# Reordering GpSimd's low parts and the head loads around the first batch boundary of a decoder layer

## The edit

- `LOW_STEP`: in every batch GpSimd subtracts the low part of the first pair of attended units after the scaling of step 22, where it was after that of step 23.
- `WO_LOW_STEPS`: the subtraction of Wo's block 5 goes from step 22 of batch 0 to step 1 of batch 1, behind that step's scaling. The others stay where they were.
- The rotary low part of item 10 goes from step 23 of batch 0 to step 0 of batch 1.
- `v_slot`: the values of the first two batches rotate through six buffers too, where they had four.
- SyncE's `store_item(10)` goes behind the loads of units 2 and 3 of batch 1.

```diff
-        LOW_STEP = {23: (0, 0), 0: (1, 1), 2: (1, 2), 6: (1, 3)}
+        LOW_STEP = {22: (0, 0), 0: (1, 1), 2: (1, 2), 6: (1, 3)}
         WO_STEPS = {(0, 12): 2, (0, 14): 3, (0, 18): 0, (0, 19): 1, (0, 20): 4, (0, 21): 5, (1, 5): 6, (1, 7): 7}
+        WO_LOW_STEPS = {(0, 13): 2, (0, 15): 3, (0, 19): 0, (0, 20): 1, (0, 21): 4, (1, 1): 5}
...
         def v_slot(n):
 
-            return n % SLOTS if n < KVH * ALONE else (n - KVH * ALONE) % V_SLOTS
+            return n % V_SLOTS
...
             load_unit(1, 1)
-            store_item(10)
 
             def stage2_batch(b, age, last):
 
                 load_unit(b, 2)
                 load_unit(b, 3)
                 if age == 1:
+                    store_item(10)
                     store_item(11)
...
                     scale_probs(b, k)
                     if k in LOW_STEP and LOW_STEP[k][0] <= age:
                         att_low(b - LOW_STEP[k][0], LOW_STEP[k][1])
-                    if age == 0 and k >= 7 and k % 2 == 1:
+                    if age == 0 and 7 <= k < SUB - 1 and k % 2 == 1:
                         rope_low(item_pair((k - 3) // 2))
-                    if age == 0 and (0, k - 1) in WO_STEPS:
-                        kt = WO_STEPS[0, k - 1]
+                    if age == 1 and k == 0:
+                        rope_low(item_pair(10))
+                    if (age, k) in WO_LOW_STEPS:
+                        kt = WO_LOW_STEPS[age, k]
                         pool.wait_ge(wo_hi_ready, WO_TURN[kt] + 1)
                         nc.gpsimd.tensor_tensor(wo_lo[:, kt, :], wo_in[:, kt, :], wo_hi[:, kt, :].bitcast(F32), ALU.subtract)\
                             .then_inc(wo_lo_ready, 1)
```

## The program it belongs to

```python
# x: (8, 256, 1024) f32; 32 heads of 32, 8 key/value heads
qkv = x @ w_qkv
xq, xk = _apply_rope(xq), _apply_rope(xk)
scores = jnp.einsum('bhsd,bhtd->bhst', xq, keys) * scale
scores = jnp.where(causal, scores, -jnp.inf)
probs = jax.nn.softmax(scores, axis=-1)
out = jnp.einsum('bhst,bhtd->bhsd', probs, values)
x = _layernorm(x + out.reshape(bs, seq, 1024) @ w_o)
# then cross-attention and the feed-forward, each with its layer norm
```

## Baseline

| what | value |
|---|---|
| median of 3 | 1255.69 us |
| the profiled execution's own time | 1253.97 us |
| its span in the trace | 1252.2 us |
| TensorE matmul busy | 1223.8 us (98%) |
| VectorE busy | 860.5 us (69%) |
| GpSimd busy | 615.8 us (49%) |
| ScalarE busy | 580.7 us (46%) |
| mean granted TensorE clock | 0.996 |
| chain that ended last | PE 85%, DVE 6%, POOL 2%, DMA 2%, SPq 2% |
| `wo_hi`,`att_hi` matmul, 256 of them | mean 409 ns |
| scaling of probabilities on GpSimd, 192 of them | 206.9 us busy, mean 1079 ns |

### Profiler output for the unedited kernel

One profiled execution on the slowest core, in us unless ns is written; L12 is line 12 of the kernel. 1 busy time (PEld: TensorE's weight loads), 2 busy tenths in 40 slices (PEclk: granted clock), 3 DMA queues, 4 the chain that ended last, 5 costly groups with the idle time before them and its releaser, 6 DMA issues.

```text
span 1252.2 us, 23604 instructions
## 1 busy us (share of the span) xinstructions
PE 1223.8 (98%) x8134; PEld 1039.8 (83%) x8134; DVE 860.5 (69%) x2486; ACT 580.7 (46%) x1659; POOL 615.8 (49%) x520
## 2 busy tenths in 40 slices
PE   8999999999999999999999999999999999899997
PEld 6888889998788888888877887888888888788886
DVE  7999989565878888788776974353453625866564
ACT  5131213546778877877860222342342524632322
POOL 3522112358766776766750000454456454975552
PEclk9999999999999999999999999999999999999999
DMA  8254435364765445435533113327142454633221
GB/s 288 70 199 137 158 120 203 120 187 135 224 186 153 131 119 152 136 108 149 148 117 109 52 37 120 133 68 269 68 166 103 145 192 152 218 138 114 89 80 68
DMA packets 130870, 174.12 MB, mean 139 GB/s; under 512 B 36672, under 2 KB 91968, under 8 KB 130112
## 3 DMA queue, kind: packets, MB, share of 16 engines
q1 hardware_dynamic: 130752, 172.62, 42.9%
HBM read 115.94 MB, written 56.62 MB: 138 GB/s over the span
## 4 chain that ended last, share of the span: by engine, by line
PE 85%; DVE 6%; POOL 2%; DMA 2%; SPq 2%; ACT 1%; issue 1%; POOLq 0%; DVEq 0%; ACTq 0%
PE bank L994 13%; PE bank L801 12%; PE bank L803 12%; PE bank L802 12%; PE bank L929 6%; PE bank L887 5%; PE bank L914 4%; PE bank L1234 4%; PE bank L1236 4%; PE bank L1235 4%; PE bank L959 2%; PE bank L852 2%; DMA vv<-v_scr 1%; PE bank L810 1%; PE bank L963 1%
## 5 line engine op out<-in xcount | busy, mean ns | idle before, releaser
L2210 POOL TENSOR_TENSOR prob<-prob,rinv 128x512 f32<-128x512 f32 x192 | 206.9, 1079 | 144.3 <-DVE rinv L1789 143.6
L1356 ACT ACTIVATE prob<-bank,nmax 128x256 f32<-128x256 f32 (+1 forms) x512 | 212.0, 430 | 73.6 <-DVE nmax L1781 72.7
L1781 DVE CUSTOM_DVE_ANT_0 bank<-bank,mask 128x256 f32<-128x256 f32 (+1 forms) x512 | 170.3, 384 | 39.0 <-issue 30.0
L929 PE MATMUL bank<-ident,prob 128*128 128x128 f32 x768 | 115.4, 273 | 1.2 <-ACT probT L1286 0.6
L929 PEld LDWEIGHTS bank<-ident,prob 128*128 128x128 f32 x768 | 94.7, 141 | 25.0 <-POOL prob L2210 2.6
L1356 ACT ACTIVATION_READ_ACCUMULATOR prob<-bank,nmax 128x1 f32 x512 | 109.7, 214 | 0.0
L994 PE MATMUL bank<-wo_hi,att_hi 128*128 128x512 f32 x256 | 104.7, 409 | 4.7 <-issue 4.7
L1942 DVE SCALAR_TENSOR_TENSOR k_lo<-bank,bA,k_hi 128x512 fp32r<-128x512 f32 x32 | 24.0, 751 | 120.6 <-ACT k_hi L1489 119.2
L914 PE MATMUL bank<-k,q 96*128 96x256 f32 (+1 forms) x512 | 103.7, 304 | 1.9 <-DMA vv<-v_scr 1.9
L994 PE MATMUL bank<-wo_hi,att_lo 128*128 128x512 f32 x256 | 101.6, 397 | 0.0
L801 PE MATMUL bank<-xc_hi,w_hi 128*128 128x512 f32 x240 | 94.8, 395 | 6.9 <-DVE xc_lo L1644 6.8
(11 more groups left out here) (222 smaller groups left out, 3295.5 us busy)
## 6 DMA issues: line engine op xcount, KB each, us to landing
q<-qk_scr SPq DMA_DIRECT2D x192, 128.0 KB, 2.9
x_st<-x_scr SPq DMA_DIRECT2D x32, 512.0 KB, 4.0
qk_scr<-rot SPq DMA_DIRECT2D x60, 256.0 KB, 2.6
xc_in<-x_cols SPq DMA_DIRECT2D x32, 256.0 KB, 4.8
y<-x SPq DMA_DIRECT2D x16, 512.0 KB, 4.4
x_scr<-y SPq DMA_DIRECT2D x16, 512.0 KB, 3.0
cx_in<-ctx_in SPq DMA_DIRECT2D x16, 512.0 KB, 5.1
x_scr<-x_st SPq DMA_DIRECT2D x16, 512.0 KB, 2.9
```

What stands on the lines that cost most here:

```text
L929: mm = nc.tensor.transpose(tb[:, at * P:(at + 1) * P], prob[:, k % 4, c:c + P], ident[:, :])
L1356: mm = nc.scalar.activation(prob[:, k % 4, i * keys:(i + 1) * keys], SBANK[pos][:, i * keys:(i + 1) * keys], ACT.Exp, bias=nmax[:, k % 4, ...
L1781: mm = nc.vector.tensor_tensor_reduce(part, part, mask[:, 2 * P - keys:2 * P], 1.0, BIGGEST, ALU.add, ALU.min, nmax[:, k % 4, i:i + 1])
L2210: nc.gpsimd.tensor_tensor(pr, pr, rinv[:, k % 4, 0:n].unsqueeze(2).to_broadcast([P, n, keys]), ALU.mult)\
```

## Forecast, written ahead of the run

TensorE was taken to bound stage 2. Gains of 2.56, 1.3 and 0.73 us, together 4.6 us at most, less 0.6 us of new waits, gave net 4.0 us and 1251.7 us, range 1249.6 to 1254.3 us.

## On the chip

New time over old: 0.9968, so close to no change.

The changed kernel takes 1250.80 us (median of 6, 1249.63 to 1253.44) beside 1255.93 us for the kernel before (median of 6): ratio 0.9968, 95% interval 0.9955 to 0.9981. The profiled executions give a smaller difference, 1250.87 against 1253.97 us. A second comparison of the same two kernels gave 1251.01 (median of 11) against 1254.37 us (median of 23), ratio 0.9973 (0.9965 to 0.9982).

The account below looks back on a forecast made before the run.

Parts of the forecast that it names:

- The first low part earlier on GpSimd: First batch boundary: attended low part begun at 304.24 ends at about 305.5, removing TensorE's idle 2.56 us.
- Kept, as later batches are bound by TensorE: After the first boundary: the net 4.0 us lies on TensorE's own path and survives to the end.
- The wait put against the gain, 0.6 us for scaled probabilities: Batch 1, steps 0 and 1: moved Wo and rotary parts among the scalings cost TensorE 0.6 us of new waits.
- The fall of the clock: Behind the first boundary's gap: granted clock 0.83 against 1.00; without the gap no fall, worth 1.3 us.
- The load wait of 0.73 us: At 318.86: loads of unit 3 no longer wait for the store of item 10, removing 0.73 us.
- The later batches I count as zero: Later batches: the low part's step to 22 gains nothing, with GpSimd busy 32.69 of 46 us.
- The way to a slower kernel that was feared: Seven batches: slack too short, last scaling delayed 1.27 us each, giving 1260.6 us; chance of slower by over 0.2%: 0.04.

Follow-up runs that it names:

- the loads' part alone: The kernel before with only the six value buffers and the store of item 10 behind two loads; 1255.09 against 1254.08 us, ratio 1.0001.

## Review

### Why the total came out right and the account of it did not

The prediction was 1251.7 us with a range of 1249.6 to 1254.3 and 0.75 for faster; the kernel takes 1250.8 us, 0.32% less than before (0.19 to 0.45%), and 0.27% less in a second comparison (0.18 to 0.35%). The main cause that it gave, a 2.56 us wait at the first batch boundary taken out and kept, is not what makes the kernel faster. Below, "1.71 us ahead at 640 us" means that TensorE started the same matmul, which the kernel before starts at 640 us, 1.71 us earlier.

**Main cause.** Two gains of like size. First, at each of five later batch boundaries TensorE had waited 0.42 us for the first attended low part; one scaling earlier on GpSimd leaves 0.18 us at the next low part instead. With this edit alone TensorE was level with the kernel before at 370 us (0.03 us behind) and 1.71 us ahead at 640 us. Second, with the changed loads TensorE no longer loses in batch 1 what it gains there: its waits for loads from 325 to 370 us, 1.2 us in the kernel before, fall to none in one trace and 0.3 us in another. (It gains 2.6 and 1.9 us in that stretch; most of the rest stands in the traces as shorter transposes of probabilities.) With GpSimd's new order but the old loads TensorE was level at 370 us (0.04 us behind); with both it was 1.18 us ahead in one trace and 1.93 in another. The loads alone brought nothing that the timing shows (ratio 1.0001, 0.9986 to 1.0017). The second gain rests on one trace with the old loads and two with the new, and which of the two edits to the loads gives it is not shown.

**The first low part earlier on GpSimd: right.** It was to begin at 304.24 and end at about 305.5, removing 2.56 us. It began at 304.25, and the first Wo product started at 306.22 where it had been 308.93.

**"Kept, as later batches are bound by TensorE": wrong, the main miss.** The gain was lost twice. GpSimd's 2.38 us for Wo block 5, moved to step 1, delays the third attended low part, and TensorE stands idle 2.51 us at 316.01. With that subtraction given to VectorE this idle time was 0.19 us, though the kernel, at 1251.14 us, was no faster for it: the gap before it grew from 0.58 to 1.56 us. And what survives meets the queue of loads. In batch 1 of the kernel before SyncE waited 8.3 us in all for values' buffers to come free, in the changed kernel not at all:

```profile
SPq L459 <- PE bank L963: 8.3, 6, 1.8
```

Three kernels with the old loads (the kernel before, GpSimd's new order, and the new order at the later boundaries alone) were up to 1.5 us apart at 330 us and start the first score of unit 1 in batch 2 at 363.48, 363.49 and 363.48. The last two waited there for its loads (0.48 us idle and under 0.1); the kernel before had waited 0.58 us for the loads of the unit before it, at 357.44, and found these landed. That the three agree to 0.01 us is therefore partly chance; what the traces show is that GpSimd's new order lost its lead of 0.7 us (at 360 us) in a wait for loads, and that the kernel that was 1.3 us behind made that up where the kernel before waited for loads. A stretch in which TensorE is 97% busy can still be set by its loads.

**The wait put against the gain, 0.6 us for scaled probabilities: wrong in kind and size.** I had put the moved Wo part among the scalings and looked for who waits for scalings. The third attended low part stands in the same queue, is needed at once, and cost 2.51 us; a further 0.58 us went to the second one. From 305 to 372 us TensorE idled for no scaled probability in the changed kernel.

**The fall of the clock: the mechanism was right, that it would go was wrong.** 1.3 us was counted for it. It came back behind the new gap: matmuls of 0.63 us where the same ones take 0.40 at full clock, for 6.8 us in one trace and 3.4 in another. With block 5 on VectorE the longest gap at the boundary was 1.56 us, and no such stretch came there. The Trainium skill, "TensorE: Matmul & The Clock Gate" (Part 1), has the array's clock passed at one of two levels, 1.2 or 2.4 GHz, by recent activity; the granted share of 0.50 in these stretches agrees with that.

**The load wait of 0.73 us: right, and too little.** It was said to be for the loads of unit 3; what TensorE waited for were those of unit 2 (units count from 0), whose values SyncE asked for at 314.94 before and at 307.97 in the changed kernel. Waits for loads before the scores were 1.9 us of TensorE's idle time in the kernel before, 0 us in the first trace of the changed kernel and 0.3 in the second. With the old order of GpSimd they came back elsewhere (2.8 us), so this is a gain only together with that order.

**"The later batches I count as zero": wrong.** I read slack from GpSimd's 32.69 busy us of 46. The wait stood in the trace as 2.1 us of "issue" before Wo products, five times 0.42, which is GpSimd's low part in program order, not TensorE's own time. Moving it one scaling earlier gave 1.7 us. The way to a slower kernel that was feared, a last scaling delayed by 1.27 us in each later batch and felt by TensorE, did not come: with this move alone TensorE waited for no scaling from 372 to 640 us.

So the forecast of 4.0 us less met a measured 5.1 us in the first comparison and 3.4 us in the second by luck: a gain that was counted and not kept and two gains that weren't counted are of like size. The two traces, 3.1 and 3.7 us, and executions of equal granted clock, 3.1 us, agree with the second comparison; in the first the median of the kernel before lay 1.6 and 1.9 us above its medians in the two later sets of executions. What stays open: why the slow stretch is 3.4 us in some executions and 6.8 in others of the same kernel, and why another, worth 1.6 us, appears near 773 us in some traces.

### What to carry to other kernels

When an instruction is moved behind another on an engine that works in order, list all that stands behind its new place and when each is needed, not only the kind that it was moved among. When a wait is removed, look for the next chain that meets the bound engine, loads above all: with the old loads GpSimd's new order was level with the kernel before at 370 us. Before work is moved from GpSimd to VectorE, look at what GpSimd starts meanwhile: with Wo's block 5 on VectorE, TensorE's gap of 2.51 us went and another grew from 0.58 to 1.56 us. Line up the same instruction in both traces; a small gain that timing can't resolve (0.9981 to 1.0007) shows there as five equal steps of 0.34 us.

### What the runs showed of the hardware

A gap of about 2.5 us on TensorE was followed by half clock for 3.4 us in some traces and 6.8 us in others, with the same instructions in front: the changed kernel has both, at 316 us. In the one with 6.8 us TensorE was 1.4 us later at 325 us. A gap of 2.12 us was followed by half clock too (Wo's block 5 a step later on GpSimd, at 331 us), and one of 2.19 us was not (the loads' part alone, at 336 us).

Some of VectorE's instructions held up GpSimd's. GpSimd's scaling of 128x512 takes 1.04 us and its subtraction of 128x512 1.28 us, except where they begin while VectorE runs a subtraction of a Wo block (1.2 to 1.5 us) or the normalisation of y (`y<-y,mv,rs`, 0.78 us). Then the scalings took 1.5 us beside y and 1.9 to 2.0 us beside Wo, and the one subtraction that was hit took 2.24 us. In each of the eight traces all 14 or 15 long ones of some 227 such instructions began inside one of these two of VectorE, and none that began so was short. With Wo's block 5 on VectorE that moved a wait of TensorE by 1 us.

The same subtraction of 128x1024 took 2.36 to 2.42 us on GpSimd and 1.20 to 1.54 us on VectorE; for block 5 it was 2.38 and 1.35 us, a factor of 1.8. The Trainium skill, "Trainium Architecture — The Big Picture" ("The five engines, in one table"), has streaming elementwise work 2x slower on GpSimd than on VectorE; these rows agree roughly, with 1.5 to 2.0.
